# A windowed-attention and global-attention block: the product with the cosines goes ahead of the preceding tile's maxima on VectorE

## The chip, the cores and the metric

The kernel runs on one core of one Trainium2 chip. The metric is the device time of one execution in microseconds; of several executions the median is given.

## The reference

The input x has 4 sequences of 1024 tokens with 128 features. Three residual parts follow one another:

```python
x = x + 0.5 * ffn(layernorm(x))      # local stage
x = x + attention(layernorm(x))      # global stage
x = x + 0.5 * ffn(layernorm(x))      # local stage again
```

`ffn` is two layers of this form (8 heads of 64, window 64):

```python
h = shift_token(x)
q, k, v = split(h @ wqkv)
q, k = l2norm(q) * qs, l2norm(k) * ksc
q = q * cos * scale + rotate_half(q) * sin * scale
k = k * cos / scale + rotate_half(k) * sin / scale
x = x + local_attention(q, k, v) @ wo        # softmax over own and previous window
h = norm(shift_token(x)) * lg + lb
a, g = split(h @ w1 + b1)
x = x + (a * gelu(g)) @ w2 + b2
```

`attention` has 16 heads of 8, rotary positions and a causal softmax over 1024 keys. All of it is float32 at the interface.

## The kernel before

The kernel is written by hand for each engine, with counting semaphores between them: every engine has one instruction stream, and its order is the order in which the code issues. Nothing is scheduled by a tool.

A local stage has two layers of 8 tiles. A tile is 128 positions of all 4 sequences. `steps` runs one step per tile, and two more to drain. The first two steps and the last tile of a layer are written out ("single steps" below); tiles 2 to 6 of a layer are a hardware loop with register counters ("loop steps"). A step has four slots, s = 0 to 3, one for each sequence, in all engines' streams. The work is skewed: in slot s of a step, the projection, normalisation and rotation are of this tile (`tile0`) and sequence s; the transposes of q and k, the scores, the maxima and the exponentials are of the item one slot earlier; sum of the exponentials, normalisation of the probabilities and the product with v are two slots earlier; attention output and layer norm are of the preceding tile (`tile1`), and the MLP is of the one before that (`tile2`).

Per slot, VectorE (the function `step` in its block) issues: the sum of the exponentials and its reciprocal (L935, L938, wait for `exp_done`), the sums of squares (L943, waits for ScalarE's squares), a clamp, a first guess and three Newton steps for the reciprocal norms (L946 to L962), the normalised q and k, `qkn` (L971), then in slot 0 nothing, in slot 1 the MLP's second gated product (L1008), in slot 2 the attention output of the preceding tile (L1043, two instructions, one for each half of the partitions), in slot 3 a copy that stages the next tile (L925). Then come the negated maxima of the scores of the item one slot earlier (`maxima`, L999, reads PSUM), in slot 1 the third gated product (L1008), `rope_cosines` (L981: `t1 = qkn * cosines`, both inputs in SBUF) and `rope_sum` (L990: adds the q half of `t2` to `t1`). Slot 1 ends with the layer's output (L1021 or L1027), slot 2 with the centring of the layer norm (L1053).

GpSimd per slot: the probabilities times their reciprocal sums (L1465), the product of the swapped halves of `qkn` with the sines into `t2` (L1478, two instructions, waits for `qkn_done`), in slot 3 the layer norm's scaling (L1443), the sum of the k half (L1487, waits for `t1_done` and `t2_done`), in slot 3 the affine (L1453, makes `hn`), and the carry of the keys (L1437).

ScalarE per slot: copy of the outputs, squares (L1279), copy of v, copies of q and k, copies of the probabilities (L1301), and last the eight exponentials (L1313, wait for `max_done`). In slot 0 the three GELUs (L1321) lie between, in slot 3 the logarithm and the exponential of the layer norm; each change of function loads a table.

TensorE per slot: the projections (L594, L584), the transposes of q and k (L607), of the probabilities (L639), the mask and the scores (L620, L625, release `s_ps`), the product with v (L655). In slot 0 the gate projections (L667), in slot 1 the linear ones (L674) and then the MLP's output (L683, needs the third gated product), in slot 2 the attention output (L693) and the mean (L701), in slot 3 the variance (L708).

The SP queue moves v between the windows, the weights and the input; it takes no part in the change.

Of the kernel before, what the change touches and what calls it, by code (L numbers as in the profile page):

```python
# [51 lines left out]
def need(eng, count, layer, n, c):  # L52

    v = count.at(layer, n, c)
    if not isinstance(v, int) or v > count.first:
        eng.wait_ge(count.sem, v)


def program(nc, x, wqkv, qkscale, wo, w1, w2, cols, rope_cos, rope_sin, bandmask, identb_d, identf_d,
            gw, g_cos, g_sin, causal, stack_tail, out):  # L60
    ctx = ExitStack()
    with ctx:  # L62
# [224 lines left out]
        def back(cur, d):  # L287

            layer0, lay, n = cur
            if not isinstance(n, int):  # L290
                return lay, n - d
            t = (lay - layer0) * NT + n - d
            return (layer0 + t // NT, t % NT) if 0 <= t < DEPTH * NT else None

        def item(cur, s, lag):

            return (back(cur, 0), s - lag) if s >= lag else (back(cur, 1), s - lag + B)
# [582 lines left out]
        def _(dve):  # L880
# [34 lines left out]
            def stage(lay, n):  # L915

                y = (y_in, y_mid)[lay % DEPTH]
                dve.wait_ge(v_ps.sem, v_ps.at(lay, n, 0))
                need(dve, qk_ps, lay, n, 0)
                if isinstance(n, int):  # L920
                    if lay % DEPTH:
                        need(dve, yo_done, lay - 1, n, 2)
                    else:
                        dve.wait_ge(n_out, 1 + BLOCKS * (2 * (lay // DEPTH) + 1))
                dve.tensor_copy(hs[:], y[:, :, bass.ds(n * P, P)]).then_inc(hs_ready.sem, 1)  # L925

            def step(cur):
                ahead, tile0, tile1, tile2 = (back(cur, d) for d in range(-1, 3))

                def sum_reciprocals(s):  # L930
                    tile, b = item(cur, s, 2)
                    if tile is None:
                        return
                    need(dve, exp_done, *tile, b + 1)
                    dve.tensor_reduce(psum_e[:, b % 2, 0, :], pr[:, b % 2, :, :], axis=AX, op=ALU.add).then_inc(esum_done.sem, 1)  # L935
                    need(dve, esum_done, *tile, b + 1)
                    need(dve, p_norm, *tile, 2 * (b - 1))
                    dve.reciprocal(psum_e[:, b % 2, 1, :], psum_e[:, b % 2, 0, :]).then_inc(rsum_done.sem, 1)  # L938
# [37 lines left out]
                def rope_cosines(s):  # L976
                    u = s % 2
                    need(dve, qkn_done, *tile0, s + 1)
                    need(dve, tab_scaled, *tile0, 2)
                    need(dve, qkt_ps, *tile0, 2 * (s - 2) + 2)  # L980
                    dve.tensor_tensor(t1[:, u, :].rearrange("p (a h d) -> p a h d", a=2, d=FD),  # L981
                                      qkn[:, u, :].rearrange("p (a h d) -> p a h d", a=2, d=FD),
                                      rope_n[:, 0, :, :].unsqueeze(2).broadcast_to([P, 2, FH, FD]),
                                      ALU.mult).then_inc(t1_done.sem, 1)
# [7 lines left out]
                def maxima(s):  # L992

                    tile, b = item(cur, s, 1)
                    if tile is None:
                        return
                    need(dve, s_ps, *tile, b + 1)
                    need(dve, exp_done, *tile, b - 1)
                    dve.tensor_reduce(nmax[:, b % 2, :], ps_s[:].rearrange("p a (u k) -> p (a u) k", k=P), axis=AX,  # L999
                                      op=ALU.max, negate=True).then_inc(max_done.sem, 1)  # L1000
# [55 lines left out]
                for s in range(B):  # L1056
                    sum_reciprocals(s)
                    if tile0 is not None:
                        squares(s)
                        newton(s, 0)  # L1060
                    if s == 1:
                        gated(0)
                    if tile0 is not None:
                        newton(s, 1)
                        newton(s, 2)
                        normalise(s)
                    if s == 1:
                        gated(1)
                    if s == 2:
                        attention_out()  # L1070
                    if s == 3 and ahead is not None:
                        stage(*ahead)
                    maxima(s)
                    if s == 1:
                        gated(2)
                    if tile0 is not None:
                        rope_cosines(s)
                        rope_sum(s)
                    if s == 1:
                        layer_out()  # L1080
                    if s == 2:
                        centre()
            xf = xT[:, :, :].rearrange("p b t -> p (b t)")
            dve.wait_ge(xt_sb, NT + 2)
            norm(0, xf, y_in, True)
            stage(0, 0)
            steps(dve, step, 0)
            norm(1, xf, y_in, False)

# [489 lines left out]
```

## Time and profile before

| what | value |
| --- | --- |
| median of 3 runs | 2765.19 us (2757.73 to 2765.9) |
| the profiled execution | 2760.76 us |
| its span, first to last instruction | 2758.9 us |
| mean granted TensorE clock | 0.942 |
| busy: TensorE, VectorE, ScalarE, GpSimd | 82%, 76%, 56%, 36% |

Busy time is the sum of the instructions' durations on an engine. The local stages fill the span from about 70 to 930 us and from about 1840 to 2700 us, the global stage lies between. The profile gives for an instruction its start, its duration and, where the engine sat idle before it, for how long and what ended the idle time. An instruction that was issued but held back by something other than a semaphore shows a longer duration.

### The profile page before, as it was taken

The page shows a single profiled execution, that of the slowest core. Times are in us where ns is not written, and L with a number is a line of the kernel's source. Part 1 is how long each engine was busy: PE and PEld are TensorE (multiplying, and loading weights), DVE is VectorE, ACT ScalarE, POOL GpSimd, SP SyncE. Part 2 cuts the span into 40 slices and gives each one's busy share as a digit, 9 for nine tenths or more (in the row PEclk, how much of TensorE's full clock was granted, in tenths as well). Part 3 has the DMA queues.
Part 4 walks back from the last instruction along what each step waited for, and adds up shares of the span by engine and source line. Part 5 has one row for each costly group of instructions (what it writes and reads, how often), then busy time and mean ns, then how long its engine had stood idle before and what let it go on. Part 6 is the DMA issues. An engine that isn't in the chain of part 4 may idle for free. (4 is left out here: it accounts for less than half of the span.)

```text
span 2758.9 us, 54452 instructions
## 1 busy us (share of the span) xinstructions
PE 2270.9 (82%) x17232; PEld 1145.2 (42%) x17232; DVE 2092.8 (76%) x4166; ACT 1549.8 (56%) x2944; POOL 992.9 (36%) x908
## 2 busy tenths in 40 slices
PE   4688887888888665999999999758888888888875
PEld 2344444444444222444444444324444444444442
DVE  3888888888888346777777777358888888888872
ACT  4466656656665432555555555346657656665662
POOL 0555556555555211000000000026555555555550
PEclk8899999999999876999999999879999999999996
DMA  2000001110000013011110111011000011100001
GB/s 84 21 22 19 19 20 34 24 28 22 19 19 20 10 47 89 32 35 32 35 35 33 34 36 33 3 31 24 20 19 21 19 34 26 28 19 19 21 18 33
DMA packets 58219, 78.22 MB, mean 28 GB/s; under 512 B 9684, under 2 KB 28968, under 8 KB 58120
## 3 DMA queue, kind: packets, MB, share of 16 engines
q1 hardware_dynamic: 58120, 76.95, 10.3%
q8 instruction: 56, 0.92, 0.1%
q14 instruction: 43, 0.35, 0.0%
HBM read 34.06 MB, written 8.39 MB: 15 GB/s over the span
## 5 line engine op out<-in xcount | busy, mean ns | idle before, releaser
L1478 POOL TENSOR_TENSOR t<-qkn,rope_n 128x512 f32<-128x512 f32 x256 | 371.6, 1473 | 536.7 <-DVE qkn L971 536.7
L1146 DVE TENSOR_REDUCE nm<-psr 128x1 f32<-128x512 f32 (+3 forms) x768 | 415.6, 555 | 156.2 <-PE psr L779 128.9
L1313 ACT ACTIVATE pr<-ps,nmax 128x128 f32<-128x128 f32 x1024 | 278.2, 383 | 245.5 <-DVE nmax L999 245.1
L1465 POOL TENSOR_TENSOR pr<-pr,psum_e 128x512 f32<-128x512 f32 x256 | 261.1, 1042 | 162.2 <-DVE psum_e L938 162.2
L594 PE MATMUL ps<-wqkv_s,hs 128*128 128x512 f32 x512 | 258.0, 628 | 43.0 <-DVE qkn L971 13.5
L776 PE MATMUL psr<-pr,prT 96*128 96x512 bf16 (+3 forms) x768 | 256.6, 336 | 43.7 <-DVE nm L1146 31.1
L1429 POOL TENSOR_TENSOR rope_n<-ropec,scl 128x128 f32<-128x128 f32 x32 | 14.7, 458 | 752.9 <-DMA scl<-qkscale 752.9
L1379 ACT ACTIVATE t<-ps 128x1024 f32<-128x1024 f32 (+3 forms) x256 | 207.1, 863 | 102.6 <-PE ps L790 102.5
L1487 POOL TENSOR_TENSOR t<-t 128x512 f32<-128x512 f32 x128 | 207.2, 1619 | 125.3 <-DVE t L981 113.0
L1301 ACT ACTIVATE prT<-psr 128x512 f32<-128x512 f32 x256 | 147.8, 599 | 165.6 <-PE psr L639 164.8
L607 PE MATMUL psr<-identf,t 128*128 128x128 f32 x1024 | 156.2, 288 | 95.1 <-DVE t L990 72.6
L639 PE MATMUL psr<-identf,pr 128*128 128x128 f32 x1024 | 166.0, 293 | 77.0 <-POOL pr L1465 67.7
L790 PE MATMUL ps<-prT,pr 96*128 96x512 bf16 (+3 forms) x768 | 227.4, 331 | 0.9 <-ACT qkn L1379 0.8
L1379 ACT ACTIVATE qkn<-ps 128x512 f32<-128x512 f32 (+3 forms) x256 | 105.8, 437 | 209.4 <-PE ps L793 203.5
L1279 ACT ACTIVATE sqk<-ps 128x1024 f32<-128x1024 f32 x128 | 136.7, 1068 | 124.1 <-PE ps L594 124.1
L607 PEld LDWEIGHTS psr<-identf,t 128*128 128x128 f32 x1024 | 120.8, 146 | 188.3 <-issue 109.4
L639 PEld LDWEIGHTS psr<-identf,pr 128*128 128x128 f32 x1024 | 119.4, 147 | 179.1 <-POOL pr L1465 87.3
L935 DVE TENSOR_REDUCE psum_e<-pr 128x8 f32<-128x1024 f32 x128 | 155.3, 1213 | 37.7 <-ACT pr L1313 37.2
L999 DVE TENSOR_REDUCE nmax<-ps 128x8 f32<-128x1024 f32 x128 | 156.2, 1220 | 30.1 <-PE ps L625 28.1
L674 PE MATMUL psr<-hn,w_s 128*128 128x512 f32 (+1 forms) x192 | 113.7, 676 | 78.1 <-DVE act_t L1008 46.7
L981 DVE TENSOR_TENSOR t<-qkn,rope_n 128x1024 f32<-128x1024 f32 x128 | 175.3, 1369 | 1.0
L990 DVE TENSOR_TENSOR t<-t 128x512 f32<-128x512 f32 x128 | 121.9, 952 | 66.7 <-POOL t L1478 58.0
(147 smaller groups left out, 4817.3 us busy)
## 6 DMA issues: line engine op xcount, KB each, us to landing
vprev<-vown SPq DMA_DIRECT2D x260, 128.0 KB, 2.2
prT<-scratch SPq DMA_DIRECT2D x64, 144.0 KB
pr<-scratch SPq DMA_DIRECT2D x192, 48.0 KB
wqkv_s<-wqkv SPq DMA_DIRECT2D x4, 768.0 KB, 4.5
scratch<-qT SPq DMA_DIRECT2D x24, 128.0 KB, 2.3
scratch<-oT SPq DMA_DIRECT2D x24, 128.0 KB, 2.3
prT<-stack_tail SPq DMA_DIRECT2D x64, 48.0 KB
prT<-x SPq DMA_DIRECT2D x8, 256.0 KB, 3.1
```

What stands on the lines that cost most here:

```text
L594: last = pe.matmul(ps_qk[:, j, :], hs[:, s, :], wqkv_s[:, j * INNER:(j + 1) * INNER], start=True, stop=True)
L607: last = pe.transpose(psr[:, bank_of(s, "qkt", j), i * P:(i + 1) * P], t1[:, b % 2, j * INNER + i * P:j * INNER + (i + 1) * P], identf[:])
L639: last = pe.transpose(psr[:, bank_of(s, "pt", h), i * P:(i + 1) * P], pr[:, b % 2, 4 * h + i, :], identf[:])
L776: last = pe.matmul(psr[:, bank, 0:hi - lo], qst[0:STACK, u, t * P:(t + 1) * P], kst[0:STACK, u, lo:hi], start=True, stop=not diag)
L790: last = pe.matmul(where[:, lo // 512, 0:hi - lo], kst[0:STACK, u, kt * P:(kt + 1) * P], qst[0:STACK, u, kt * P + lo:kt * P + hi], start=T ...
L981: dve.tensor_tensor(t1[:, u, :].rearrange("p (a h d) -> p a h d", a=2, d=FD), qkn[:, u, :].rearrange("p (a h d) -> p a h d", a=2, d=FD), r ...
L1146: dve.tensor_reduce(nm[:, u % 2, half, t:t + 1], psr[:, bank, 0:cols_n], axis=AX, op=ALU.max, negate=True).then_inc(p1_max.sem, 1)
L1313: last = act.activation(pr[:, u, j, :], ps_s[:, j // 4, (j % 4) * P:(j % 4 + 1) * P], ACT.Exp, bias=nmax[:, u, j:j + 1])
L1379: act.activation(pT[c], (ps_qk, ps_s)[bank][:].rearrange("p a q -> p (a q)")[:, 0:n], ACT.Exp, scale=float(GD) ** -0.5).then_inc(p2_exp.se ...
L1465: pool.tensor_tensor(half, half, psum_e[:, b % 2, 1, 4 * h:4 * h + 4].unsqueeze(2).broadcast_to([P, 4, P]), ALU.mult).then_inc(p_norm.sem, 1)
L1478: pool.tensor_tensor(dst, src, tab, ALU.mult).then_inc(t2_done.sem, 1)
L1487: pool.tensor_tensor(t1[:, u, INNER:], t1[:, u, INNER:], t2[:, u, INNER:], ALU.add).then_inc(rotk_done.sem, 1)
```

## The change

`rope_cosines(s)` (L981) is issued ahead of `maxima(s)` instead of behind it, in every slot of every step that has a tile to rotate. In slot 1 it so also goes ahead of `gated(2)`. No semaphore, count, buffer or instruction of another engine changes.

```diff
--- before.py
+++ after.py
@@ -1070,11 +1070,12 @@
                         attention_out()
                     if s == 3 and ahead is not None:
                         stage(*ahead)
+                    if tile0 is not None:
+                        rope_cosines(s)
                     maxima(s)
                     if s == 1:
                         gated(2)
                     if tile0 is not None:
-                        rope_cosines(s)
                         rope_sum(s)
                     if s == 1:
                         layer_out()
```

The streams of TensorE, ScalarE, GpSimd and SP are the same in both kernels. First VectorE in slot 1 of a single step, with the semaphores for which an instruction waits. Before:

```order
L971 TENSOR_TENSOR qkn<-ps,rn 128x1024 [waits t1_done,t2_done,rn_step]
L1008 SCALAR_TENSOR_TENSOR act_t<-psr,cols_s,gel 128x512 [waits gelu_done,a_ps]
L999 TENSOR_REDUCE nmax<-ps 128x8 [waits exp_done,s_ps]
L1008 SCALAR_TENSOR_TENSOR act_t<-psr,cols_s,gel 85x512 [waits gelu_done,a_ps]
L981 TENSOR_TENSOR t<-qkn,rope_n 128x1024 [waits qkt_ps,tab_scaled,qkn_done]
L990 TENSOR_TENSOR t<-t 128x512 [waits t1_done,t2_done]
L1021 SCALAR_TENSOR_TENSOR y_mid<-psr,cols_s,y_att 64x4x128 [waits w2_ps]
L1021 SCALAR_TENSOR_TENSOR y_mid<-psr,cols_s,y_att 64x4x128
```

and with the change:

```order
L971 TENSOR_TENSOR qkn<-ps,rn 128x1024 [waits t1_done,t2_done,rn_step]
L1008 SCALAR_TENSOR_TENSOR act_t<-psr,cols_s,gel 128x512 [waits gelu_done,a_ps]
L981 TENSOR_TENSOR t<-qkn,rope_n 128x1024 [waits qkt_ps,tab_scaled,qkn_done]
L999 TENSOR_REDUCE nmax<-ps 128x8 [waits exp_done,s_ps]
L1008 SCALAR_TENSOR_TENSOR act_t<-psr,cols_s,gel 85x512 [waits gelu_done,a_ps]
L990 TENSOR_TENSOR t<-t 128x512 [waits t1_done,t2_done]
L1021 SCALAR_TENSOR_TENSOR y_mid<-psr,cols_s,y_att 64x4x128 [waits w2_ps]
L1021 SCALAR_TENSOR_TENSOR y_mid<-psr,cols_s,y_att 64x4x128
```

The product with the cosines moved up by two places, and maxima and third gated product moved down by one; each waits for the same as before.

VectorE in slot 2 of a single step, from the normalisation to the first instruction of the next slot. Before:

```order
L971 TENSOR_TENSOR qkn<-ps,rn 128x1024 [waits t1_done,t2_done,rn_step]
L1043 TENSOR_TENSOR y_att<-psr,y_in 64x4x128 [waits wo_ps]
L1043 TENSOR_TENSOR y_att<-psr,y_in 64x4x128
L999 TENSOR_REDUCE nmax<-ps 128x8 [waits exp_done,s_ps]
L981 TENSOR_TENSOR t<-qkn,rope_n 128x1024 [waits qkt_ps,tab_scaled,qkn_done]
L990 TENSOR_TENSOR t<-t 128x512 [waits t1_done,t2_done]
L1053 TENSOR_TENSOR hc<-y_att,psr 128x512 [waits hn_done,y1_done,mean_ps]
L935 TENSOR_REDUCE psum_e<-pr 128x8 [waits exp_done]
```

and with the change:

```order
L971 TENSOR_TENSOR qkn<-ps,rn 128x1024 [waits t1_done,t2_done,rn_step]
L1043 TENSOR_TENSOR y_att<-psr,y_in 64x4x128 [waits wo_ps]
L1043 TENSOR_TENSOR y_att<-psr,y_in 64x4x128
L981 TENSOR_TENSOR t<-qkn,rope_n 128x1024 [waits qkt_ps,tab_scaled,qkn_done]
L999 TENSOR_REDUCE nmax<-ps 128x8 [waits exp_done,s_ps]
L990 TENSOR_TENSOR t<-t 128x512 [waits t1_done,t2_done]
L1053 TENSOR_TENSOR hc<-y_att,psr 128x512 [waits hn_done,y1_done,mean_ps]
L935 TENSOR_REDUCE psum_e<-pr 128x8 [waits exp_done]
```

The product now stands directly behind the second half of the attention output, and the maxima behind it.

ScalarE at the end of slot 0 of a loop step, from the second GELU on, the same in both kernels (`ISA` and `REGISTER_ALU` are instructions of the sequencer alone):

```order
L1321 ACTIVATE gel<-psr,cols_s 128x512 [waits g_ps]
L56 REGISTER_ALU
L1321 ACTIVATE gel<-psr,cols_s 85x512 [waits g_ps]
L56 REGISTER_ALU [waits max_done]
L1313 ACT_TABLE_LOAD
L1313 ACTIVATE pr<-ps,nmax 128x128 [waits pt_ps]
L1313 ACTIVATE pr<-ps,nmax 128x128 x7
```

Nothing moved here; the instruction that waits for the maxima stands ahead of the load of the exponential's table.

## Rows read from the trace of the kernel before

**Rows 1.** The page: busy time of each engine, and the clock in 40 slices.

```profile
PE 2270.9 (82%) x17232; PEld 1145.2 (42%) x17232; DVE 2092.8 (76%) x4166; ACT 1549.8 (56%) x2944; POOL 992.9 (36%) x908
...
PEclk8899999999999876999999999879999999999996
```

**Rows 2.** Timeline of slot 1, ninth step: start us, duration us, engine, line, operation.

```profile
503.63 1.23 DVE L971 TENSOR_TENSOR qkn<-ps,rn 128x1024 f32<-128x1024 f32 x1
...
505.43 1.22 DVE L999 TENSOR_REDUCE nmax<-ps 128x8 f32<-128x1024 f32 x1
...
506.70 0.75 DVE L1008 SCALAR_TENSOR_TENSOR act_t<-psr,cols_s,gel 85x512 f32<-85x512 f32 x1
...
507.67 2.85 PE L683 MATMUL psr<-act_t,w_s 128*128 128x512 f32 x6
...
510.55 1.51 DVE L1021 SCALAR_TENSOR_TENSOR y_mid<-psr,cols_s,y_att 64x512 f32<-64x512 f32 x2 [1.18 <-PE psr L683]
```

**Rows 3.** Timeline of slot 2 of the same step.

```profile
517.84 1.23 DVE L971 TENSOR_TENSOR qkn<-ps,rn 128x1024 f32<-128x1024 f32 x1
...
518.98 1.38 DVE L1043 TENSOR_TENSOR y_att<-psr,y_in 64x512 f32<-64x512 f32 x2
519.14 2.50 POOL L1478 TENSOR_TENSOR t<-qkn,rope_n 128x512 f32<-128x512 f32 x2 [3.46 <-DVE qkn L971]
...
520.39 1.23 DVE L999 TENSOR_REDUCE nmax<-ps 128x8 f32<-128x1024 f32 x1
...
521.65 2.18 ACT L1313 ACTIVATE pr<-ps,nmax 128x128 f32<-128x128 f32 x8 [2.33 <-DVE nmax L999]
...
524.19 1.21 DVE L935 TENSOR_REDUCE psum_e<-pr 128x8 f32<-128x1024 f32 x1
```

**Rows 4.** Timeline of slot 3 of the same step.

```profile
532.95 2.16 ACT L1313 ACTIVATE pr<-ps,nmax 128x128 f32<-128x128 f32 x8
...
536.55 1.21 DVE L935 TENSOR_REDUCE psum_e<-pr 128x8 f32<-128x1024 f32 x1
```

**Rows 5.** Timeline of slot 0 of the next step.

```profile
543.22 1.23 DVE L971 TENSOR_TENSOR qkn<-ps,rn 128x1024 f32<-128x1024 f32 x1
...
544.79 1.23 DVE L999 TENSOR_REDUCE nmax<-ps 128x8 f32<-128x1024 f32 x1 [0.35 <-PE ps L625]
...
546.48 1.28 ACT L1313 ACT_TABLE_LOAD   x1
...
547.78 2.18 ACT L1313 ACTIVATE pr<-ps,nmax 128x128 f32<-128x128 f32 x8
...
549.99 1.22 DVE L935 TENSOR_REDUCE psum_e<-pr 128x8 f32<-128x1024 f32 x1 [1.09 <-ACT pr L1313]
```

**Rows 6.** Groups by form, VectorE: count, busy us, mean ns, idle before.

```profile
L981 DVE TENSOR_TENSOR t<-qkn,rope_n 128x1024 f32<-128x1024 f32 x128 | 175.3, 1369 | 1.0
...
L999 DVE TENSOR_REDUCE nmax<-ps 128x8 f32<-128x1024 f32 x128 | 156.2, 1220 | 30.1 <-PE ps L625 28.1
```

**Rows 7.** Timeline of the very first slot, which has no maxima.

```profile
74.90 1.22 DVE L981 TENSOR_TENSOR t<-qkn,rope_n 128x1024 f32<-128x1024 f32 x1
...
74.95 3.52 POOL L1478 TENSOR_TENSOR t<-qkn,rope_n 128x512 f32<-128x512 f32 x2 [41.88 <-DVE qkn L971]
...
78.50 0.69 DVE L990 TENSOR_TENSOR t<-t 128x512 f32<-128x512 f32 x1 [2.37 <-POOL t L1478]
```

**Rows 8.** Timelines at two other slots: product with cosines beside L1478.

```profile
131.45 3.47 POOL L1478 TENSOR_TENSOR t<-qkn,rope_n 128x512 f32<-128x512 f32 x2 [3.46 <-DVE qkn L971]
...
132.42 1.39 DVE L981 TENSOR_TENSOR t<-qkn,rope_n 128x1024 f32<-128x1024 f32 x1
...
382.87 2.50 POOL L1478 TENSOR_TENSOR t<-qkn,rope_n 128x512 f32<-128x512 f32 x2 [3.30 <-DVE qkn L971]
...
384.14 2.30 DVE L981 TENSOR_TENSOR t<-qkn,rope_n 128x1024 f32<-128x1024 f32 x1
```

**Rows 9.** Timeline of the tail: the MLP's output behind long idleness.

```profile
2735.99 5.45 PE L683 MATMUL psr<-act_t,w_s 128*128 128x512 f32 x6 [0.93 <-DVE act_t L1008]
```

## The prediction

> **What bounds the kernel now.** Four views were read in this order: busy shares, groups of instructions by form, waits, and the timeline of single slots. The busy shares name no engine: TensorE is busy 82% of the span and VectorE 76% [rows 1]. The two local stages are 32 steps (2 stages, 2 layers, 8 tiles) of four slots, so each slot's last wait has to be read. All times are offsets from T, the end of the normalise product L971 in its slot.
>
> Slot 1 ends by a loop through TensorE. L971 ends at 504.86 (T). The maxima L999 run 505.43 to 506.65, the last gated product L1008 506.70 to 507.45, and L683, which needs it, starts at 507.67. The layer output L1021 waited 1.18 us for L683 and starts at T+5.69 [rows 2]. The cosine product L981, now to go ahead, runs in the shadow of L683.
>
> Slot 2 has no gap on VectorE: 518.98 to 524.19 are covered, and L935 opens slot 3 at T+5.12 (T = 519.07). The exponentials L1313 start 0.03 us after the maxima end and finish at 523.83, 0.36 before L935, which needs them [rows 3].
>
> Slot 3: the exponentials end at 535.11, 1.44 before L935 at 536.55, so L935 has that slack [rows 4]. Slot 0: the maxima wait 0.35 for the scores. The table load starts at 546.48 and the exponentials at 547.78, and L935 waits 1.09 for them [rows 5]. All 128 maxima together waited 28.1 us for scores. L981 has a mean of 1369 ns [rows 6], 0.15 above an undisturbed one [rows 7].
>
> **What L981 meets in its new place.** GpSimd starts the sine product L1478, two instructions, 0.07 us after T [rows 3]. The rows show that L981 and a half of L1478 exclude each other:
> - L981 directly behind L971, as the change has it in slot 0, occurs once in each stage, before there are maxima: L981 takes 1.22, L1478 takes 3.52 instead of 2.50, and L990 starts 0.03 after it [rows 7].
> - L981 that comes 0.97 after L1478's start waits for the first half, ends at +2.36, and L1478 takes 3.47. At +1.27 it has lost: it takes 2.30, to +3.57, and L1478 keeps 2.50 [rows 8].
>
> So it costs 1.0 us of GpSimd or 1.1 of VectorE, according to who is first.
>
> The Trainium skill (SBUF — State Buffer, Who interferes with whom) says that a VectorE instruction with two SBUF inputs and a GpSimd one that reads SBUF exclude each other for a whole instruction. By this rule the sum is the one below; without exclusion slots 1 and 2 would lose one length of L981 alone, the time of rival A. The trace agrees with the rule: 2.30 against 1.22.
>
> **The change part by part.** It adds no instruction, DMA or semaphore. In 126 of 128 slots L981 goes ahead of L999 (the first slot of a stage has no maxima). Nothing on SP moves; on GpSimd the order stays and L1478's halves spread.
>
> Slot 1. L981 arrives at T+0.57 behind the second L1008, inside L1478's first half, and ends at T+0.08+2.36 = T+2.44. L999 runs T+2.36 to 3.58, the third L1008 T+3.63 to 4.38, L683 starts at T+4.44 instead of T+2.81: 1.63 later, and L1021, 2.88 behind it, with it. 28 steps have this slot with an MLP tile in flight: **+46 us**. Its ends are 0.97 a step, if L1478 doesn't hold L981 up (27 us), and 1.9, if it does longer (53 us). L990 now meets GpSimd's L1487 and ends about 1 us later, by T+5.5, before L1021, at no cost; the cover is the wait for L683, and without it that would be 1 us more a step.
>
> Slot 2. L981 arrives behind the two-half L1043, at T+1.32 if it starts as L999 does there now, 0.03 after L1043's end [rows 3]. That is +1.25 after L1478's start, between +0.97 (in) and +1.27 (lost), nearest the lost one, so I take lost: it ends at T+0.07+3.57 = T+3.64, L999 at T+4.9, the exponentials run T+4.93 to 7.11 and L935 stands at T+7.14 to 7.2 instead of T+5.12: +2.0 to 2.1. 29 steps: **+60 us**. The other end: it gets in, ends at T+2.54, L999 at T+3.80, the exponentials at T+6.0, L935 +0.95: +28 us.
>
> The Trainium skill (VectorE: DVE Perf Modes, Two Vector instructions with no wait between them) says that an instruction is held until all earlier ones have finished if its inputs or output start in another quadrant than the last ones did. L1043's second half starts at partition 64, so L981 is held and would come at +1.25 (+60 us); with the usual start 0.08 before the end of the one in front it would come at +1.14 and get in (+28 us). The trace agrees for L999.
>
> Slot 3. The copy L925 and then one half of L1478 come first, so L981 ends about where it did and L999 after it: the exponentials end 2.0 late, 1.44 of it slack [rows 4], and L935 comes 0.6 late. GpSimd's own chain, L1478, the scaling by rstd and the affine that makes hn, keeps its times, and the gate projection and GELU of slot 0 hang on that. So those 0.6 vanish again in slot 0. The ends are 0 and, if they don't, 30 x 0.6 = 18 us; the 1.09 that L935 waits in slot 0 [rows 5] is nearer, so 0.
>
> Slot 0. L981 fills the wait for the scores: -0.35. The maxima end about T+2.4 instead of T+1.57, T itself about 0.3 late. In single steps the table load doesn't wait for the maxima and starts at T+2.03, the exponentials at T+3.33: the delay is covered. In the 20 loop steps the wait for max_done stands ahead of the table load, in the order of ScalarE. So load and exponentials follow the maxima: 2.4+0.3+0.1+1.3 = T+4.1 instead of T+3.33 [rows 5], 0.8 a step: **+16 us**. Between 0 (gate chain later too) and 26 (T 0.8 late).
>
> The first tiles of both stages have neither MLP nor attention output. There L981 ends at T+1.26 and L935 comes up to 0.46 later: some 8 slots, **+3 us**.
>
> **Sum**: 46 + 60 + 16 + 3 = 125 us. The profiled execution took 2760.76 (span 2758.9 and 1.9 around it), 4.4 below the median 2765.19. So 2760.8 + 125 = 2886, and against the median 2890. A measurement of this kernel tells about 0.3%, 8 us, from no change.
>
> **Rivals.**
> - A: in slot 2 L981 gets in between the halves. 46 + 28 + 16 + 3 = 93, **2858**. For it: the decision falls within a few hundredths of a us, and it lies inside the known ends. Against it: L999's start there now. Chance 0.27.
> - B: only slot 1 pays, since the exponentials of slots 2 and 0 are not what L935 waits for. 46, **2811**. Against it: slot 2 has only 0.36 us of slack [rows 3]. Chance 0.08.
> - C: the longer gaps let TensorE's clock fall. TensorE gains about 1.6 us of idleness ahead of L683. Now the granted clock stays at nine tenths or more through nearly all of both stages [rows 1], the upper level of 2.4 GHz but for short stretches; in the tail, behind long idleness, L683 took 5.45 where it takes 2.85 in slot 1 [rows 2, 9], the level of 1.2 GHz. 28 x 2.6 = 73 on top: **2963** if always, some 2927 if every second time. For it: the tail. Against it: the gaps of 1.6 us stay short beside that. Chance 0.12.
> - D, the other side: the waits for scores are what is bought back. L981 fills them (28.1 us [rows 6]), and GpSimd's k sum L1487, which waited for L981, starts earlier. 2765 - 28 = **2737**. It decides if the consumers of the maxima have over 1.2 us of slack in slots 1 and 2. Against it: 0.22 us between the gated product and L683 in slot 1, 0.36 in slot 2 [rows 2, 3]. Chance 0.04. No measurable difference, that is gain and slack cancel, **2765**: 0.04.
> - That the change does nothing is excluded by the order of the instructions, which shows the exchange in all slots.
>
> **How the numbers follow.** The forecast has 0.45, A 0.27, B 0.08, C 0.12, D 0.04, no difference 0.04. Faster 0.04, same 0.04, slower 0.92. The forecast's own range is 2874 to 2918 (slot 0 at 0 below; slots 0 and 3 at 26 and 18 above). The range for 8 in 10 takes in A and every second fall of the clock and leaves out B, D, no change and full C: 2825 to 2930.
>
> **What would show it.** L981's mean rises to about 1.8 us and L1478's pair to 3.5 in slots 0, 1 and 3. In slot 1 L683 starts at T+4.4 and L1021's wait for it grows to about 1.9 us. In slot 2 L981 takes 2.3 and L935 waits for L1313 (in A 1.22 and a shorter wait). In loop steps the table load of slot 0 starts behind the maxima. A step rises by about 4 us. The prediction is wrong if L683 keeps its start behind L655, if L1478 keeps 2.50 in slot 1, or if the step grows by less than 2 us.

## The result, and the profile after

| what | before | after |
| --- | --- | --- |
| median | 2765.49 us (2757.73 to 2765.9) | 2909.19 us (2907.22 to 2913.07) |
| ratio, 95% interval | | 1.0528 [1.0507, 1.0550] |
| the profiled execution; its span | 2760.76; 2758.9 us | 2907.22; 2905.4 us |
| mean granted TensorE clock | 0.942 | 0.925 |

The change makes the kernel 144 us slower. The forecast was 125 us, 2890; the measured time is inside its range. Two terms of the sum missed, though: slot 0 was put at half of what it costs, and slot 3 at nothing. In the experiments below, a time given for a kernel is likewise the median of its executions.

The page of after, which answers to [rows 1]:

```profile
PE 2317.3 (80%) x17232; PEld 1170.7 (40%) x17232; DVE 2169.9 (75%) x4166; ACT 1548.7 (53%) x2944; POOL 1058.9 (36%) x908
...
PEclk8999999999999967899999999779999999999996
```

VectorE is busy 77 us longer, its share of the span no larger. So look for waits. The groups of after by form, with the columns of [rows 6] (count, busy us, mean ns, idle before):

```profile
L981 DVE TENSOR_TENSOR t<-qkn,rope_n 128x1024 f32<-128x1024 f32 x128 | 256.0, 2000 | 5.6 <-DVE qkn L971 4.0
...
L935 DVE TENSOR_REDUCE psum_e<-pr 128x8 f32<-128x1024 f32 x128 | 156.1, 1219 | 119.8 <-ACT pr L1314 119.3
...
L1314 ACT ACTIVATE pr<-ps,nmax 128x128 f32<-128x128 f32 x1024 | 278.7, 383 | 413.2 <-DVE nmax L999 412.9
...
L1314 ACT ACT_TABLE_LOAD x30 | 38.5, 1283 | 31.3 <-DVE nmax L999 31.1
...
L667 PE MATMUL psr<-hn,w_s 128*128 128x512 f32 x128 | 86.7, 766 | 21.3 <-POOL hn L1454 10.1 <-ACT vown L1263 9.6 <-ACT gel L1322 1.6
```

L981's mean went from 1369 [rows 6] to 2000 ns. The sum of the exponentials L935 waits 119 us for them, and the exponentials (L1314 here, L1313 before: behind the change lines of after are one higher) wait 413 us for the maxima. The table load of the exponentials waited 0.5 us in all before; now it waits 31.3, of which 31.1 are for the maxima.

Timelines next, T being the end of L971 as in the prediction. Slot 1 of the ninth step in after, to be laid beside [rows 2] (T = 538.78):

```profile
538.86 3.46 POOL L1479 TENSOR_TENSOR t<-qkn,rope_n 128x512 f32<-128x512 f32 x2 [4.00 <-DVE qkn L971]
539.35 1.84 DVE L981 TENSOR_TENSOR t<-qkn,rope_n 128x1024 f32<-128x1024 f32 x1
...
542.25 0.73 DVE L1008 SCALAR_TENSOR_TENSOR act_t<-psr,cols_s,gel 85x512 f32<-85x512 f32 x1
...
543.13 2.81 PE L683 MATMUL psr<-act_t,w_s 128*128 128x512 f32 x6 [1.47 <-DVE act_t L1008]
...
545.99 1.51 DVE L1021 SCALAR_TENSOR_TENSOR y_mid<-psr,cols_s,y_att 64x512 f32<-64x512 f32 x2 [2.40 <-PE psr L683]
```

The product comes at T+0.57 inside the first half of the sine product and ends at T+2.41, which makes the pair 3.46 long. L683 starts at T+4.35 and the layer output at T+7.21; in the kernel before they stood at T+2.81 and T+5.69.

Slot 2 of the same step, beside [rows 3] (T = 554.49):

```profile
554.40 1.38 DVE L1043 TENSOR_TENSOR y_att<-psr,y_in 64x512 f32<-64x512 f32 x2
554.57 2.51 POOL L1479 TENSOR_TENSOR t<-qkn,rope_n 128x512 f32<-128x512 f32 x2 [3.46 <-DVE qkn L971]
...
555.82 2.34 DVE L981 TENSOR_TENSOR t<-qkn,rope_n 128x1024 f32<-128x1024 f32 x1
...
558.19 1.22 DVE L999 TENSOR_REDUCE nmax<-ps 128x8 f32<-128x1024 f32 x1
...
561.66 1.22 DVE L935 TENSOR_REDUCE psum_e<-pr 128x8 f32<-128x1024 f32 x1 [0.86 <-ACT pr L1314]
```

The product comes 1.25 behind the start of L1479, is not let in, and takes 2.34. L1479 keeps its 2.51. L935 stands at T+7.17; in the kernel before it stood at T+5.12.

Slot 3 of the same step and slot 0 of the tenth, a single one, beside [rows 4, 5] (T = 568.61 and 582.27):

```profile
574.53 1.22 DVE L935 TENSOR_REDUCE psum_e<-pr 128x8 f32<-128x1024 f32 x1 [0.49 <-ACT pr L1314]
...
576.53 1.87 PE L667 MATMUL psr<-hn,w_s 128*128 128x512 f32 x2 [0.65 <-ACT vown L1263]
...
582.31 1.22 DVE L981 TENSOR_TENSOR t<-qkn,rope_n 128x1024 f32<-128x1024 f32 x1
582.36 3.54 POOL L1479 TENSOR_TENSOR t<-qkn,rope_n 128x512 f32<-128x512 f32 x2 [3.25 <-DVE qkn L971]
...
584.65 1.28 ACT L1314 ACT_TABLE_LOAD   x1
...
588.15 1.22 DVE L935 TENSOR_REDUCE psum_e<-pr 128x8 f32<-128x1024 f32 x1 [1.52 <-ACT pr L1314]
```

In slot 3 L935 waits 0.49 and comes at T+5.92, half a microsecond late. In slot 0 the product goes first (1.22), and the table load, at T+2.38, does not wait for the maxima.

Slot 0 of the twelfth step, a loop step, looks different. After (T = 699.27), then before (T = 651.79):

```profile
699.44 3.48 POOL L1479 TENSOR_TENSOR t<-qkn,rope_n 128x512 f32<-128x512 f32 x2 [3.51 <-DVE qkn L971]
699.47 2.33 DVE L981 TENSOR_TENSOR t<-qkn,rope_n 128x1024 f32<-128x1024 f32 x1 [0.20 <-DVE qkn L971]
...
701.72 1.21 DVE L999 TENSOR_REDUCE nmax<-ps 128x8 f32<-128x1024 f32 x1
...
703.03 1.28 ACT L1314 ACT_TABLE_LOAD   x1 [2.25 <-DVE nmax L999]
...
706.53 1.22 DVE L935 TENSOR_REDUCE psum_e<-pr 128x8 f32<-128x1024 f32 x1 [2.89 <-ACT pr L1314]
```

```profile
650.56 1.23 DVE L971 TENSOR_TENSOR qkn<-ps,rn 128x1024 f32<-128x1024 f32 x1 [0.20 <-DVE rn L962]
...
651.96 2.50 POOL L1478 TENSOR_TENSOR t<-qkn,rope_n 128x512 f32<-128x512 f32 x2 [3.30 <-DVE qkn L971]
...
657.20 1.22 DVE L935 TENSOR_REDUCE psum_e<-pr 128x8 f32<-128x1024 f32 x1 [0.87 <-ACT pr L1313]
```

Here the product takes 2.33, and L935 comes at T+7.26 instead of T+5.41. The row of L971 of before shows why the product comes at T+0.20 and not at T+0.04: in a loop step an instruction that waits for its own engine's last result stands 0.20 behind it. GpSimd starts at T+0.17 in both kernels. So the trace of before already held both numbers of this race.

Where the time went, from the starts of L971 in all 32 steps: how much longer the stretch from each slot's L971 to the next one is than before, in us, summed over the steps, without the way through the global stage, that is from the last L971 of the first local stage to the first of the second (the lower rows are the experiments of the next section):

| kernel | slot 0 | slot 1 | slot 2 | slot 3 | sum |
| --- | --- | --- | --- | --- | --- |
| after | 32.0 | 44.4 | 61.2 | 7.0 | 144.7 |
| e1_slot0 | 31.4 | 11.9 | -2.6 | -0.6 | 40.2 |
| e1_slot1 | -0.1 | 44.1 | -0.4 | -1.2 | 42.4 |
| e1_slot2 | 4.3 | -0.2 | 61.1 | 1.9 | 67.2 |
| e1_slot3 | 3.3 | -0.2 | -0.4 | 6.0 | 8.7 |
| e2_nosine_before | -1.9 | -2.7 | -3.2 | -32.6 | -40.3 |
| e2_nosine_after | 17.0 | 27.5 | 27.7 | -33.0 | 39.1 |
| e2_slot0_wait | 15.7 | -0.1 | -1.6 | -0.4 | 13.6 |
| e2_slot2_ahead | 1.5 | -0.1 | 28.6 | -0.3 | 29.7 |
| e3_slot1_gated | 5.7 | 12.4 | -0.2 | -0.5 | 17.4 |
| e3_recip_late2 | 6.8 | -30.0 | 61.5 | -0.2 | 38.1 |
| e3_recip_late | 121.0 | 105.6 | 29.9 | 84.3 | 340.8 |
| e4_tables_behind | -1.5 | 0.2 | -2.4 | -4.2 | -8.0 |

In after the slot 1 column is 1.50 to 1.59 in each of the 28 steps that the prediction counted, the slot 2 column 2.03 to 2.14 in 29. These two are regular to within a tenth.

### The profile page after: what moved, and what is told of

It reads as the page before. It is cut to its first block and busy times, and to the rows that moved or that the text cites. A ratio compares the mean times of both kernels' runs of the same rounds, so it can differ in the third digit from the quotient of the medians.

```text
span 2905.4 us, 54452 instructions
## 1 busy us (share of the span) xinstructions
PE 2317.3 (80%) x17232; PEld 1170.7 (40%) x17232; DVE 2169.9 (75%) x4166; ACT 1548.7 (53%) x2944; POOL 1058.9 (36%) x908
## 5 line engine op out<-in xcount | busy, mean ns | idle before, releaser
L1479 POOL TENSOR_TENSOR t<-qkn,rope_n 128x512 f32<-128x512 f32 x256 | 419.8, 1660 | 543.4 <-DVE qkn L971 543.4
L1314 ACT ACTIVATE pr<-ps,nmax 128x128 f32<-128x128 f32 x1024 | 278.7, 383 | 413.2 <-DVE nmax L999 412.9
L594 PE MATMUL ps<-wqkv_s,hs 128*128 128x512 f32 x512 | 257.9, 627 | 42.4 <-DVE qkn L971 13.6
L981 DVE TENSOR_TENSOR t<-qkn,rope_n 128x1024 f32<-128x1024 f32 x128 | 256.0, 2000 | 5.6 <-DVE qkn L971 4.0
L639 PE MATMUL psr<-identf,pr 128*128 128x128 f32 x1024 | 181.7, 316 | 97.9 <-POOL pr L1466 88.9
L935 DVE TENSOR_REDUCE psum_e<-pr 128x8 f32<-128x1024 f32 x128 | 156.1, 1219 | 119.8 <-ACT pr L1314 119.3
L1488 POOL TENSOR_TENSOR t<-t 128x512 f32<-128x512 f32 x128 | 210.3, 1643 | 57.3 <-DVE t L981 39.1
L639 PEld LDWEIGHTS psr<-identf,pr 128*128 128x128 f32 x1024 | 134.1, 160 | 200.2 <-POOL pr L1466 112.9
L674 PE MATMUL psr<-hn,w_s 128*128 128x512 f32 (+1 forms) x192 | 130.9, 770 | 92.3 <-ACT vown L1263 60.5
L584 PE MATMUL psr<-wqkv_s,hs 128*128 128x512 f32 x256 | 138.8, 624 | 52.3 <-DVE hc L1053 51.8
L943 DVE TENSOR_REDUCE ss<-sqk 128x16 f32<-128x1024 f32 x128 | 155.0, 1211 | 17.0 <-ACT sqk L1280 17.0
```

What stands on the lines that cost most here:

```text
L594: last = pe.matmul(ps_qk[:, j, :], hs[:, s, :], wqkv_s[:, j * INNER:(j + 1) * INNER], start=True, stop=True)
L639: last = pe.transpose(psr[:, bank_of(s, "pt", h), i * P:(i + 1) * P], pr[:, b % 2, 4 * h + i, :], identf[:])
L1314: last = act.activation(pr[:, u, j, :], ps_s[:, j // 4, (j % 4) * P:(j % 4 + 1) * P], ACT.Exp, bias=nmax[:, u, j:j + 1])
L1479: pool.tensor_tensor(dst, src, tab, ALU.mult).then_inc(t2_done.sem, 1)
L1488: pool.tensor_tensor(t1[:, u, INNER:], t1[:, u, INNER:], t2[:, u, INNER:], ALU.add).then_inc(rotk_done.sem, 1)
```

## The experiments

Three theories went in. **E**, that of the prediction: the product and the halves of the sine product exclude each other, and what consumes the maxima or the third gated product has little slack. **O**: the order alone, a product of 1.2 us that stands in front. **G**: GpSimd's sine product, 1 us longer, is what costs.

### One slot at a time

Four kernels make the exchange in slot 0, 1, 2 or 3 alone (here slot 1):

```diff
+                    if tile0 is not None and s == 1:
+                        rope_cosines(s)
                     maxima(s)
                     if s == 1:
                         gated(2)
                     if tile0 is not None:
-                        rope_cosines(s)
+                        if not (s == 1):
+                            rope_cosines(s)
                         rope_sum(s)
```

In this and the later cuts of code, `...` and `[...]` stand for what is left out.

> Only slot 0 has the product with the cosines ahead of the maxima. Theory E (the product is held by a half of the sine product on GpSimd, and what counts is the one consumer of the maxima with no slack): in loop steps the product loses the race for the first half by 0.03 us and the table load waits for the maxima, 1.9 us in 15 steps and 0.8 in 5, nothing in single steps: +32 us (28 to 36). Theory O (order alone: the maxima come one undisturbed product, 1.2 us, later wherever they are late, no matter what GpSimd does): with the 0.35 us filled in, 0.85 in 20 steps, +17. Theory G (the longer sine product on GpSimd is what costs): under +10, as the k sum of slot 0 is hardly later.

> Only slot 1 has the exchange. Theory E: the third gated product ends 1.8 us late and the MLP output L683 starts 1.5 late in 28 steps: +44 us (41 to 47). Theory O: 1.2 less 0.22 of slack in 28 steps, +27. Theory G: GpSimd has slack until the layer output, +0 to 5.

> Only slot 2 has the exchange. Theory E: the product waits for both halves of the sine product, the exponentials end 2.4 us late and the next slot opens 2.1 late in 29 steps: +61 us (58 to 64). Theory O: 1.2 less 0.36 of slack, +25. Theory G: the sine product keeps 2.50 here, +0 to 5.

> Only slot 3 has the exchange. Theory E: the exponentials end 2 us late, 1.4 of it slack, and GpSimd's chain to hn, which slot 0 hangs on, keeps its times: +5 us (0 to 12); with the other three the parts add up to the whole, +144 (the sum of the four within 8 of it). Theory O: 1.2 is within the slack, 0. Theory G: 0.

Measured against a kernel before of 2763.26: slot 0 2803.20, ratio 1.0135 [1.0107, 1.0162]; slot 1 2806.52, 1.0157 [1.0139, 1.0174]; slot 2 2828.03, 1.0231 [1.0211, 1.0251]; slot 3 2773.68, 1.0045 [1.0029, 1.0061]. By the medians that is +39.9, +43.3, +64.8 and +10.4 us: slots 1 and 3 lie in the ranges of theory E, slot 0 is 4 above its range, slot 2 just above. What theories O and G had expected is too little in every slot. Each slot pays in its own column of the table, as much as in the whole change. But the four sums of the table add up to 158.5 us where the whole costs 144.7, and 8 had been allowed for. Most of the surplus is slot 1's column in e1_slot0, 11.9 us; it stands in eleven loop steps, in five with 0.5 to 0.6 and in six with 1.4 to 1.6. Slot 1 of the thirteenth step, one of the five (T = 735.14):

```profile
729.17 2.08 PE L674 MATMUL psr<-hn,w_s 128*128 128x512 f32 x2 [2.95 <-ACT vown L1265]
...
732.75 1.96 PE L674 MATMUL psr<-hn,w_s 128*128 128x512 f32 x2
...
735.41 1.10 PE L625 MATMUL ps<-kT,qT 64*64 64x128 f32 x32
...
736.58 1.23 DVE L999 TENSOR_REDUCE nmax<-ps 128x8 f32<-128x1024 f32 x1 [0.78 <-PE ps L625]
...
741.59 1.51 DVE L1027 SCALAR_TENSOR_TENSOR hc<-psr,cols_s,y_att 64x512 f32<-64x512 f32 x2 [1.20 <-PE psr L683]
```

and of the same step of after (T = 774.23):

```profile
768.25 2.08 PE L674 MATMUL psr<-hn,w_s 128*128 128x512 f32 x2 [2.96 <-ACT vown L1263]
...
771.72 1.13 PE L674 MATMUL psr<-hn,w_s 128*128 128x512 f32 x2
...
776.56 1.21 DVE L999 TENSOR_REDUCE nmax<-ps 128x8 f32<-128x1024 f32 x1
```

In both kernels slot 0 ended late and L674, behind a gap of 3 us on TensorE, took 2.08 where it takes 1.12 in before: the granted clock was at the level of 1.2 GHz (0.50 of full speed from 768 to 771 us in after, 0.52 from 729 to 735.5 us in e1_slot0). In e1_slot0 the second one took 1.96 as well, the scores L625 started at T+0.27, the maxima at T+1.44 instead of T+0.56, and the layer output (L1027 in this step) at T+6.45 instead of T+5.82. In after the second L674 was back at 1.13 in this step. That is not the rule there: in six other loop steps of after it took 1.96 to 2.08 too, and the scores came as late (in the twelfth step from T+0.35 on, for 1.98). But with the product in front the maxima are not due before T+2.33 in after, which covers late scores but for 0.1 us at most (slot 1 costs 1.58 or 1.59 instead of some 1.52 in three steps). So the clock of rival C falls in both kernels, and the whole change does not pay for it in slot 1.

### The order alone

The sine product shrinks to one of its 32 columns, in the order of before and in that of after. Part of the rotation is left out, and GpSimd's pair takes 0.41 to 0.52 us in the order of before.

```diff
-                            src = qkn[...][:, :, :, (1 - a) * 32:(2 - a) * 32]
-                            dst = t2[...][:, :, :, a * 32:(a + 1) * 32]
+                            src = qkn[...][:, :, :, (1 - a) * 32:(1 - a) * 32 + 1]
+                            dst = t2[...][:, :, :, a * 32:a * 32 + 1]
...
```

> The order of before, with the sine product on GpSimd cut from 32 columns of each head's half to 1 (the rest of t2 is left out and keeps old values), so that it no longer holds VectorE. It is the base for the next kernel. Theory E: faster than before by 10 to 60 us, since slots 0 and 3 lose their blocked instructions and the chain to hn starts 3 us earlier. Theory O: same as before but for that chain.

> The changed order in all slots, with the sine product cut in the same way. Against e2_nosine_before, not against before. Theory E: only the order is left: 1.0 in slot 1 (28 us), 0.95 in slot 2 (28 us), up to 0.9 in loop steps of slot 0 (up to 18): +55 to +75 us, half of the change's 144, and the product takes 1.22 everywhere. Theory O: the exclusion plays no part, +144 again (130 to 155).

2723.64, ratio 0.9850 [0.9824, 0.9876], 43 us faster than before, and 2805.83, 1.0134 [1.0111, 1.0158]. In the order of after the product takes 1.23 on the mean, so hardly anything holds it any more:

```profile
L981 DVE TENSOR_TENSOR t<-qkn,rope_n 128x1024 f32<-128x1024 f32 x128 | 157.8, 1233 | 5.6 <-DVE qkn L971 4.0
...
L1481 POOL TENSOR_TENSOR t<-qkn,rope_n 128x16 f32<-128x16 f32 x256 | 125.7, 513 | 551.1 <-DVE qkn L971 551.1
```

The other direction is left: a half of the sine product (L1481 here) takes 513 ns on the mean, where it takes 250 in the order of before.

The exchange then costs 82 us by the medians and 79.4 by the table: 18.9, 30.2, 30.9 and -0.4 in the four slots. That is the part of theory O. A step costs 0.87 to 0.90 in slot 1 in 26 of the 28 steps that count, and 0.92 to 1.02 in slot 2 in 30 of 32; the rest of those two columns lies in the first tiles and in two odd steps. The hold on VectorE makes the other 65, by the differences of the columns 13 in slot 0, 14 in slot 1, 30 in slot 2 and 7 in slot 3. This split is an estimate, as the kernel without most of the sine product has other waits too. The expected 55 to 75 for the order alone was too low. The -32.6 in slot 3's column does not say on what the way from slot 3 to slot 0 hangs: in nearly every step `hn` and L935 both come 1.2 us earlier.

### The race in slots 0 and 2

In e2_slot0_wait slot 0 has the exchange, and GpSimd's sine product waits there for the product with the cosines:

```diff
+                        if s == 0:
+                            need(pool, t1_done, *tile, s + 1)
                         for a in range(2):
```

> Slot 0 alone as in e1_slot0, and there GpSimd's sine product also waits for the product with the cosines, so that this always wins. Theory E with the lost race: the product ends at T+1.4 instead of T+2.5 in the 15 loop steps that lost it, and the delay falls from 1.9 to 0.8 us: +18 us against before (12 to 24), where e1_slot0 has +37. If the race isn't what made slot 0 dearer: +37 or more, as the sine product now starts 1.2 us later everywhere.

2779.62, ratio 1.0057 [1.0037, 1.0076]: +13 us, in the expected 12 to 24. Slot 0 of the twelfth step (T = 652.52):

```profile
652.71 1.23 DVE L981 TENSOR_TENSOR t<-qkn,rope_n 128x1024 f32<-128x1024 f32 x1 [0.20 <-DVE qkn L971]
...
655.17 1.28 ACT L1316 ACT_TABLE_LOAD   x1 [0.76 <-DVE nmax L999]
```

The product takes 1.23 from T+0.19, the table load starts at T+2.65 instead of T+3.76, and the slot's column is 15.7 instead of 31.4. So half of slot 0's cost is the lost race, half the product in front. By theory O alone the wait would have changed nothing.

In e2_slot2_ahead slot 2's product goes ahead of the attention output L1043 too:

```diff
+                    if s == 2 and tile0 is not None:
+                        rope_cosines(s)
                     if s == 2:
                         attention_out()
...
                     if tile0 is not None:
-                        rope_cosines(s)
+                        if s != 2:
+                            rope_cosines(s)
                         rope_sum(s)
```

> Slot 2 alone, and the product goes ahead of the attention output L1043 too, directly behind L971, so that it wins against the sine product. Same delay of the maxima by the order alone, no hold. Theory E: product 1.22, sine product 3.52, maxima end at T+3.8, L935 at T+6.1 instead of 7.15: +29 us (25 to 36) against +64 in e1_slot2. If the hold isn't what counts: +64 again; if the longer sine product is (theory G): more than +64.

2794.89, ratio 1.0109 [1.0085, 1.0134]: +28 us, in the expected 25 to 36; slot 2 pays 28.6 instead of 61.1. Slot 2 of the ninth step (T = 523.40):

```profile
523.43 1.23 DVE L981 TENSOR_TENSOR t<-qkn,rope_n 128x1024 f32<-128x1024 f32 x1
523.48 3.54 POOL L1483 TENSOR_TENSOR t<-qkn,rope_n 128x512 f32<-128x512 f32 x2 [3.46 <-DVE qkn L971]
...
524.57 1.38 DVE L1043 TENSOR_TENSOR y_att<-psr,y_in 64x512 f32<-64x512 f32 x2
...
529.51 1.21 DVE L935 TENSOR_REDUCE psum_e<-pr 128x8 f32<-128x1024 f32 x1
```

The product starts 0.05 before L1483, the sine product here, wins, takes 1.23 and makes the pair 3.54. Theory G falls here: GpSimd's pair is 1.0 us longer than in after's slot 2, and the step costs 1.0 us less.

### What slot 1 is paid through

e3_slot1_gated puts the third gated product behind the product with the cosines and ahead of the maxima:

```diff
-                    maxima(s)
+                    if tile0 is not None and s == 1:
+                        rope_cosines(s)
                     if s == 1:
                         gated(2)
+                    maxima(s)
                     if tile0 is not None:
-                        rope_cosines(s)
+                        if s != 1:
+                            rope_cosines(s)
                         rope_sum(s)
```

> Slot 1 alone, with the third gated product ahead of the maxima: normalise, second gated product, product with cosines, third gated product, maxima. The maxima are then as late as in e1_slot1 or later (by 0.7 us), the gated product is only 0.35 us late. Theory E (slot 1 is paid through the MLP output L683, not through the exponentials): +10 us against before (6 to 16). If the late maxima and exponentials of slot 1 are what costs: +43 or more, as in e1_slot1.

2787.51, ratio 1.0078 [1.0055, 1.0100]. Slot 1 of the ninth step (T = 510.61):

```profile
512.94 0.74 DVE L1008 SCALAR_TENSOR_TENSOR act_t<-psr,cols_s,gel 85x512 f32<-85x512 f32 x1
...
513.82 2.81 PE L683 MATMUL psr<-act_t,w_s 128*128 128x512 f32 x6 [0.33 <-DVE act_t L1008]
...
516.67 1.51 DVE L1021 SCALAR_TENSOR_TENSOR y_mid<-psr,cols_s,y_att 64x512 f32<-64x512 f32 x2 [1.27 <-PE psr L683]
```

L683 starts at T+3.21 and the layer output at T+6.06, 0.38 later than before; slot 1's column falls from 44.1 to 12.4. The exponentials start at T+4.23, later than in after, at no cost. So slot 1 is paid through L683 and the MLP's output, not through the maxima. The run is nevertheless 24 us slower than before, more than expected. Of that 5.7 us stand in slot 0, in three steps of 1.8 to 2.0. In each of them the second pair of the gate projection L667 took 1.91 or 1.92 where it takes 1.02 in before, so the clock was at the level of 1.2 GHz (the granted clock from 327 to 330 us, in the sixth step, is 0.50), and the scores behind it came at T+0.6 to T+0.9. The last three steps of e1_slot2 show the same, for 1.8 us each. Why the clock fell in these steps is open. Another 7.6 us of the profiled execution stand in the way through the global stage, which the change does not touch; in e1_slot0 and e4_tables_behind it is as much longer than in the one profiled execution of before.

### Two attempts to gain

The reciprocals L938 release GpSimd's scaling of the probabilities, and beside that scaling L946 took 1.03 us in slot 2 of before's ninth step where its neighbours of the same size take 0.17. e3_recip_late moves the reciprocals behind the Newton steps in all slots, e3_recip_late2 in slot 2 alone (shown):

```diff
                     sum_reciprocals(s)
+                    if tile0 is None or not (s == 2):
+                        reciprocals(s)
...
                         newton(s, 2)
+                        if s == 2:
+                            reciprocals(s)
                         normalise(s)
```

> The same in all four slots. Theory E: slot 2 as above; in the other slots the transposes of the probabilities wait longer on TensorE, and the scores, exponentials and GELUs behind them come up to 2 us late: -20 to +100, slower likeliest (+40).

> A try at a faster version by the same exclusion: the order of before, but in slot 2 the reciprocal of the exponentials' sums, which lets GpSimd start on the probabilities, is issued behind the Newton steps, so that the clamp L946 is no longer held 0.86 us by GpSimd's second half. Theory E: slot 2 has no gap on VectorE and gains 0.86 in 29 steps, -25 us, unless the probabilities, 3.5 us later, hold up the scores: then 0 to +30. Theory O: no gain, 0 or slower.

3117.75, ratio 1.1281 [1.1253, 1.1309], and 2802.33, 1.0135 [1.0114, 1.0156]. Both lie outside what was expected: +355 us where -20 to +100 was, and +39 where it was -25, or 0 to +30 if the probabilities held up the scores. Slot 2 of the ninth step in e3_recip_late2 (T = 525.25; reciprocals L943, scaling L1474):

```profile
523.79 0.20 DVE L943 RECIPROCAL psum_e<-psum_e 128x8 f32<-128x8 f32 x1
...
524.07 2.04 POOL L1474 TENSOR_TENSOR pr<-pr,psum_e 128x512 f32<-128x512 f32 x2 [6.20 <-DVE psum_e L943]
...
527.18 1.10 PE L625 MATMUL ps<-kT,qT 64*64 64x128 f32 x32
...
532.15 1.21 DVE L935 TENSOR_REDUCE psum_e<-pr 128x8 f32<-128x1024 f32 x1
```

The way from slot 1's L971 to that of slot 2 does get 1 us shorter (-30.0). But the scaling now starts at T-1.18 instead of T-5.43, the transposes of the probabilities stand ahead of the scores in TensorE's order, the scores start at T+1.93 instead of T-0.13, and L935 follows at T+6.90 instead of T+5.12 (+61.5). So the early reciprocals, which looked like a mere hindrance to L946, pay for early scores. What makes up the 355 us of e3_recip_late was not taken apart; its mean granted clock was 0.891.

e4_tables_behind keeps VectorE's order of before; GpSimd scales the rope tables of slot 0 (0.82 us) behind the probabilities instead of ahead:

```diff
-                    if s == 0 and back(cur, 0) is not None:
-                        scale_tables(*back(cur, 0))
...
+                    if s == 0 and back(cur, 0) is not None:
+                        scale_tables(*back(cur, 0))
```

> The order on VectorE is that of the kernel before. One thing is changed, on GpSimd, in slot 0: the scaling of the next tile's rope tables (L1429, two instructions, 538.83 to 539.65 in the ninth step, 0.82 us together) is issued behind the normalised probabilities (L1465) instead of ahead of them. Theory E says that slot 0 ends by a chain that begins on GpSimd: probabilities L1465, their transposes L639 on TensorE (540.74), then gate projections, GELUs, table load, exponentials, and L935 waits 1.09 for them. By it the probabilities come 0.8 us earlier and the end of slot 0 with them, by 0.6 to 0.8 us in each of 30 steps: 20 us faster, 2743 (2735 to 2752 against a kernel before of 2763). The trace would show L935 of slot 0 at T+4.7 instead of T+5.4 and the wait ahead of it gone or under 0.4. If slot 0 hangs on hn alone, which keeps its time, nothing changes (within 3 us). If the scaled tables come too late for the product with the cosines or for the sine product of slot 0, the run is slower by up to 0.8 us a step, 25 us.

2758.96 against 2767.76, ratio 0.9968 [0.9957, 0.9979]: faster, but by 9 us, not 20. Slot 0 of the tenth step (T = 538.90; the scaling of the probabilities is L1463 here):

```profile
533.18 1.94 PE L667 MATMUL psr<-hn,w_s 128*128 128x512 f32 x2
533.29 2.03 POOL L1463 TENSOR_TENSOR pr<-pr,psum_e 128x512 f32<-128x512 f32 x2
...
535.16 0.69 ACT L1321 ACTIVATE gel<-psr,cols_s 128x512 f32<-128x512 f32 x1 [2.40 <-PE psr L667]
...
535.75 0.59 ACT L1287 ACTIVATE qT<-psr 128x512 f32<-128x512 f32 x1
...
536.48 0.63 PE L639 MATMUL psr<-identf,pr 128*128 128x128 f32 x4 [0.90 <-ACT qT L1287]
...
544.70 1.22 DVE L935 TENSOR_REDUCE psum_e<-pr 128x8 f32<-128x1024 f32 x1 [1.33 <-ACT pr L1313]
```

The scaled probabilities came 0.8 us earlier, and TensorE's second four transposes L639 waited 0.90 for ScalarE's copy L1287 instead. That copy stands behind the first GELU, which needs the gate projection L667, and this needs `hn`. In this step L667 took 1.94 instead of 1.10, by the lower clock, which makes the copy later still; but in the loop steps where it took 1.12 L639 waited 0.39 for the copy too. So 0.2 of the 0.8 us could be gained before the next bound: the way from slot 3 to slot 0 gets 0.2 shorter in most steps. The wait of L935 in slot 0 did not go (1.33). Slot 0's own changes go both ways: 0.5 to 0.9 us less in eight steps, in all of which L667 took 1.10 or 1.12, and up to 0.4 more in most of the others, where it took up to 2.07. How far the 9 us are the new order and how far it is where the clock fell is not shown.

## Why the prediction was right, and where it was not

- **Slot 1, 46 us: right, 44.4.** L683 at T+4.35 (forecast 4.44), the pair 3.46, the product's end T+2.41 (2.44). The layer output came at T+7.21, 0.1 earlier than worked out, 1.52 a step instead of 1.63, 42.6 in 28 steps. The third gated product ended at T+4.20, earlier than the forecast 4.38, and L683 followed it by 0.15 instead of the 0.06 that the sum allowed; these two misses partly cancel, which is luck. e3_slot1_gated shows that the way is L683. The wait of L1021 was put at 1.9 and is 2.40, since L990 ended earlier than the bound of T+5.5.
- **Slot 2, 60 us: right, 61.2.** The race that had to be decided within hundredths went as taken: product 2.34, pair 2.51, L935 at T+7.17. Rival A needed the product in between the halves and falls with these rows; e1_slot2 shows the 61.1 alone, and e2_slot2_ahead that the same slot with the race won costs 28.6, close to A's 28.
- **Slot 0, 16 us: the failing step, 32.0.** That is also above the 26 that the forecast gave as the end of this term. The prediction took the rows of a single step, where the product directly behind L971 goes first, put the end of the maxima at T+2.4, and used that number for the 20 loop steps. In 15 of them the sine product starts at T+0.17 and the product at T+0.20, which loses the race; the maxima end at T+3.66, the load starts at T+3.76 instead of the forecast T+2.8, and the step pays 1.65 to 2.02. In the other five, one loop of the second stage, GpSimd came at T+0.25 to 0.27 (once at T+0.45) and the product, at T+0.19 or 0.20, won; those paid 0.52 to 0.91, around the 0.8 of the forecast. That the 0.8 fits there is partly luck: it holds 0.3 us for a late T, which belongs to slot 3 and not to a time counted from T, while the load came at T+2.65 and the exponentials of before at T+3.02 to 3.24 in 17 of the 20 loop steps, not at T+3.33. The mechanism was right, that the load waits for the maxima in loop steps alone: the sum of the single steps is -0.2, though single ones differ by up to 0.9 either way. The mis-sized term is the product's duration there, and e2_slot0_wait, where it is 1.23, gives 15.7. For the same reason the mean of L981 rose to 2.0 us and not to 1.8.
- **Slot 3, 0 us: 7.0.** The prediction let the 0.6 us by which L935 comes late vanish, as the gate projection hung on `hn` alone. L935 was 0.5 late, and of that 0.13 to 0.17 remained in 18 steps and 0.32 to 0.38 in eight, some 5.5 us together. The row of L667 in the groups names one way: 9.6 us of idle time for ScalarE's copy of v (L1263), which before was none; the copy stands behind the exponentials, which were 2 us late. In the tenth step L667 started at 576.53, behind the copy, at T+7.92 of slot 3 instead of T+7.49, although `hn` came at T+6.55, no later than before (T+6.61). So the gate projection no longer hung on `hn` alone, and this is what the term had wrong. That the copy is all of it is not shown: L667 is up to 0.4 late, and 0.15 of it remains in most steps.
- **First tiles, 3 us: 4.0**, as 1.8 in slot 1's column, 0.3 in slot 2's and 1.9 in slot 3's.
- **Rival B** (slot 1 alone) is out: slots 2 and 0 pay 93 us. **Rival D** is out, although its gain is real in part: the wait of the maxima for the scores fell from 28.1 [rows 6] to 14.0 us, and was not what the slots ended by. **Rival C**: the granted clock fell from 0.942 to 0.925, and L674 took 2.08 in a number of steps, but L683, on which C's price rested, kept its 2.81 in slot 1. In e1_slot0, e1_slot2 and e3_slot1_gated the lower clock did reach the path, for some 12, 5 and 6 us.

The Trainium skill (SBUF — State Buffer, Who interferes with whom) says that issue order decides who blocks, and that the first keeps the shared port for its whole instruction. The traces agree: at T+0.17 against T+0.20 the product takes 2.33, at T+0.26 against T+0.19 it takes 1.23.

The Trainium skill (VectorE: DVE Perf Modes, Two Vector instructions with no wait between them) says that an instruction whose operands start in another quadrant than the last ones did is held until the earlier ones have finished. The traces agree: behind L1043's upper half L981 starts 0.04 after its end [the row at 555.82], while L1043's lower half behind L981 starts 0.09 before its end in e2_slot2_ahead.

## What to carry to other kernels

Lay the moved instruction's start beside the start of what it excludes, in every form in which the code is issued: a loop with register counters and a written-out step differ by 0.1 to 0.2 us in how fast a wait is passed, and here that decided some 13 to 16 us in slot 0. Before something is moved ahead of a releasing instruction, ask what hangs on the release; a product of 1.2 us cost 1.5 us a step in slot 1 and 2.1 in slot 2, since the maxima and the gated product had 0.2 to 0.4 us of slack and the product itself was held. And a cost that stands early in a slot may pay for an earlier release: moving the reciprocals later saved 30 us in one place and lost 61 in the next.

## What had not been expected of the hardware

- In slot 0 of a loop step the product, which waits for its own engine's last result, started 0.20 us behind it, in a single step 0.03 to 0.05. GpSimd's start behind the same instruction moved from T+0.08 to T+0.16 to 0.18 in three of the four loops and to T+0.25 or more in the last, in before and in after. Which of the two is first then changes from one loop to another.
- Where slot 0 ended late, L674 stood behind a gap of 3 us on TensorE, and the granted clock fell in different places: at once in the thirteenth step of after and of e1_slot0 (2.08 instead of 1.12), over by the second L674 in the one (1.13) and not in the other (1.96); only at the second L674 in the fifth step of e1_slot0 (1.12, then 2.08); and not at all in its eleventh step, behind 2.94 us (1.13 twice). What decides between them is open.
- The effects of single slots do not add up to the whole, by 14 of 145 us, though each slot's own column agrees with the whole change's to 1 us.
